# Two tiles, of 250 and 240 nodes, in place of a last tile of 490 in a two-layer graph network

## The chip, the cores and the metric

One core of a Trainium2 chip runs the whole program. The metric is device time in microseconds, the median of several executions. TensorE is PE, VectorE is DVE, ScalarE is ACT, GpSimd is POOL, and SyncE is SP, which here issues most DMAs.

## The reference

6,250 nodes of 128 features, 100,000 edges of 8 types, two layers. Edges come sorted by target; targets are `floor(6250 u^2)` of uniform `u`, so late nodes have fewer edges each than early ones.

```python
h = relu(layernorm(x)); h = relu(h @ proj_w.T + proj_b)
for l in range(2):
    trans = einsum('nh,tdh->tnd', h, edge_W[l])       # 8 types
    agg = segment_sum(trans[edge_type, src], dst)     # over sorted targets
    gi, gh = agg @ wih[l].T + bih[l], h @ whh[l].T + bhh[l]
    r, z = sigmoid(i_r + h_r), sigmoid(i_z + h_z)
    n = tanh(i_n + r * h_n)
    h = relu((1 - z) * n + z * h)
out = x + h @ out_w.T + out_b
```

## The kernel before

**Nodes in tiles.** The state `hT` and the edge sums `acc` lie on 128 partitions (features) with one column per node. Nodes are worked on in 12 tiles of 480 (four chunks of 120 rows) and a last one, `LATE`, of 490 (five chunks of 98). A prologue normalizes `x` on POOL (L613), turns and projects it on PE (L961, L968), and writes each tile as three bf16 parts to a node table in memory (SP, L519). A tile's store waits for DVE's last part (L1391).

**Edges in groups.** 782 groups of 128 edges; four groups are a slot, four slots a round, 49 rounds. Of each layer's early groups (160 in layer 0, 192 in layer 1) the sums are made from counts of edges instead. For every other group POOL issues one indirect gather (L635) that brings 128 rows of the table. For each slot PE multiplies the gathered rows by one-hots of target and type (L1159; L1180 for the narrow windows of early rounds), ACT copies the sums out of PSUM (L857, L880, L883), PE multiplies them by the eight type weights (L1167, L1253), and DVE adds each group's window of 24 columns to `acc` (L1740) and makes the one-hots of the next round (L1662). Gathered rows lie in 6 places, so POOL may be six slots ahead of PE.

**Tiles inside rounds.** As targets are sorted, a tile's sums are complete once the targets have passed its end. `schedule` (L1574) works out on the chip in which round each tile begins, at most one per round, and every engine reads the flag and the tile's number (`round_tile`, L433). Under the flag, `piece` (L478, a branch on the engine) puts parts of the tile's gated update between the parts of the round: on PE the products r and hn (L1057), in (L1063), z (L1067) and the turning into rows or the output product (`to_rows`, L1071); on ACT sigmoid, tanh, relu and copies (L784 to L809); on DVE the steps of `before_tanh` (L1486), `new_state` (L1497) and the rests of the bf16 parts or the final add (`left_rows`, L1515; `last_part`, L1532).

**The end of a layer.** Tile 12, the last, is never begun in a round. The last round has three slots of four groups and one of two. Its slots 2 and 3 share one type product of six groups (L1253, into `end_ps`), and DVE adds six windows behind it. Every engine then tests `first < LATE` (whether tiles or passes are left, which they are not here), jumps over that code, and runs the last tile of 490 columns. In layer 0 its rows are stored (SP, L559), and POOL's first gather of layer 1 waits for that store. In layer 1 its rows are the last of the output (L588).

**Start of the program.** ACT and DVE both wait for the four small bias loads (`bias_in`), the last of them `out_b` broadcast to all rows: ACT ahead of its first square root (L717), DVE ahead of the sums of biases (L1397), which stand ahead of the first scales.

## Time and profile before

| what | value |
|---|---|
| median of 3 runs | 1636.12 us (1635.45 to 1638.14) |
| the profiled execution | 1632.83 us |
| its span | 1630.9 us, 32,387 instructions |
| PE busy | 1408.7 us (86%), mean granted clock 0.957 |
| POOL busy | 1192.2 us (73%) |
| DVE / ACT busy | 802.0 us (49%) / 497.2 us (30%) |
| chain that ended last | PE 35%, POOL 30%, issue 13%, DVE 9%, DMA 9% |

The busy share of PE says little of what a cut is worth: it is an average over stages with different limits. The order to read in is: which engine works without a pause that another one causes, where that engine does wait, and what the chain of waits holds at these places. Times in rows are from the start of the span.

### The profile page before, as it was taken

The numbers are of one execution on the slowest core, as the hardware profiler recorded it, in microseconds if no ns is written. First come the engines' busy times: TensorE is split into PE (matmuls) and PEld (weight loads), VectorE is DVE, ScalarE is ACT, GpSimd is POOL, SyncE is SP. The second block draws the span as 40 slices with busy tenths as digits, with TensorE's granted clock in tenths as the row PEclk, the third lists the DMA queues.
The fourth block names the chain that finished last, engine by engine and source line by source line (L and its number), as shares of the span: only waits on it lengthen the run. The fifth ranks groups of instructions, "written<-read, shape, count | busy, mean of one in ns | idle before, by whom it ended". The sixth has DMA issues, their size and how long they took to land.

```text
span 1630.9 us, 32387 instructions
## 1 busy us (share of the span) xinstructions
PE 1408.7 (86%) x10419; PEld 997.1 (61%) x10420; DVE 802.0 (49%) x3340; ACT 497.2 (30%) x946; POOL 1192.2 (73%) x1278
## 2 busy tenths in 40 slices
PE   6689998999998868988875999999999987898886
PEld 4456665666565646766653656656656555677765
DVE  7877372735442356566444223323624225555544
ACT  5353251716153123333221111111716212222222
POOL 7577777777777777777745777777777777777773
PEclk9799999999999989999897999999999988999989
DMA  7725849384754433333325898886354473333331
GB/s 167 193 79 158 274 132 302 102 280 131 251 183 112 132 87 96 96 95 95 95 60 178 277 308 280 302 264 181 80 164 113 129 175 102 90 97 89 89 86 50
DMA packets 183251, 251.84 MB, mean 154 GB/s; under 512 B 24302, under 2 KB 156555, under 8 KB 183115
## 3 DMA queue, kind: packets, MB, share of 16 engines
q0 software_dynamic: 58176, 119.22, 26.5%
q1 hardware_dynamic: 122948, 130.73, 25.8%
q8 instruction: 78, 1.28, 0.3%
q10 hardware_dynamic: 1991, 0.13, 0.1%
q14 instruction: 58, 0.48, 0.1%
HBM read 211.87 MB, written 38.12 MB: 153 GB/s over the span
## 4 chain that ended last, share of the span: by engine, by line
PE 35%; POOL 30%; issue 13%; DVE 9%; DMA 9%; ACT 2%; DVEq 2%; ACTq 0%; SPq 0%; POOLq 0%
POOL gath L635 30%; PE ps L1116 6%; PE ps L1093 6%; PE ps L1188 5%; PE ps L1053 5%; DMA gath<-node_table,srcT 5%; PE ps L1180 4%; PE ps L1167 3%; PE ps L1159 3%; DMA blocks<-node_table 2%; DMA kept_counts<-counts 2%; DVE acc L1760 1%; DVE work L1618 1%; DVE acc L1740 1%; ACT counts L832 1%
## 5 line engine op out<-in xcount | busy, mean ns | idle before, releaser
L635 POOL DMA_INDIRECT gath<-node_table,srcT x1212 | 1157.5, 955 | 406.7 <-issue 360.0
L1760 DVE TENSOR_TENSOR acc<-ps,acc 128x16 f32 x864 | 150.6, 174 | 549.5 <-PE ps L1188 425.2
L1116 PE MATMUL ps<-counts,blocks 128*128 128x504 f16 (+3 forms) x1764 | 388.8, 372 | 10.3 <-DMA blocks<-node_table 9.6
L894 ACT COPY sums_sb<-ps 128x512 f32<-128x512 f32 x216 | 126.2, 585 | 610.4 <-PE ps L1180 592.5
L1116 PEld LDWEIGHTS ps<-counts,blocks 128*128 128x128 bf16 x1764 | 168.3, 98 | 182.2 <-DMA blocks<-node_table 17.9
L1180 PE MATMUL ps<-onehot,gath 128*128 128x128 bf16 x2592 | 185.3, 223 | 61.8 <-DMA gath<-node_table,srcT 55.8
L1180 PEld LDWEIGHTS ps<-onehot,gath 128*128 128x128 bf16 x2592 | 164.1, 100 | 105.1 <-DMA gath<-node_table,srcT 71.0
L1188 PE MATMUL ps<-sums_sb,wT 128*128 128x128 f32 x1728 | 219.9, 282 | 9.3 <-ACT sums_sb L894 9.3
L1188 PEld LDWEIGHTS ps<-sums_sb,wT 128*128 128x128 f32 x1728 | 209.6, 196 | 18.1 <-ACT sums_sb L894 11.3
L1093 PE MATMUL ps<-work 128*128 128x392 bf16 x983 | 193.8, 331 | 22.1 <-DVE work L1618 9.8
L832 ACT CAST counts<-ps 128x392 f16<-128x392 f32 x429 | 186.3, 497 | 65.1 <-PE ps L1093 53.1
L1167 PEld LDWEIGHTS ps<-sums_sb,wT 128*128 128x128 f32 x1344 | 162.2, 198 | 17.6 <-issue 11.2
L1697 DVE TENSOR_SCALAR onehot<-iota_n,narrow_code 128x132 bf16<-128x132 bf16 x864 | 172.1, 272 | 0.1
L1167 PE MATMUL ps<-sums_sb,wT 128*128 128x96 f32 x1344 | 165.3, 280 | 7.5 <-ACT sums_sb L880 5.5
L1093 PEld LDWEIGHTS ps<-work 128*128 128x128 bf16 x983 | 86.1, 98 | 110.1 <-issue 48.6
L1740 DVE TENSOR_TENSOR acc<-ps,acc 128x24 f32 x348 | 63.6, 183 | 181.9 <-PE ps L1167 129.6
L1159 PE MATMUL ps<-onehot,gath 128*128 128x192 bf16 x1044 | 106.5, 257 | 35.2 <-DMA gath<-node_table,srcT 26.9
L1159 PEld LDWEIGHTS ps<-onehot,gath 128*128 128x128 bf16 x1044 | 92.4, 102 | 60.4 <-issue 40.7
L1053 PE MATMUL ps<-hT,wT 128*128 (+1 forms) x156 | 89.2, 659 | 22.7 <-DVE work L1519 10.2
L857 ACT COPY sums_sb<-ps 128x768 f32<-128x768 f32 x80 | 62.8, 797 | 145.9 <-PE ps L1159 126.4
L1616 DVE TENSOR_SCALAR work<-iota_h,lo_place 128x384 bf16<-128x384 f16 (+8 forms) x192 | 91.5, 477 | 14.6 <-PE ps L1093 14.3
L1662 DVE TENSOR_SCALAR onehot<-iota_b,code 128x192 bf16<-128x192 bf16 x352 | 85.1, 305 | 0.0
(201 smaller groups left out, 795.8 us busy)
## 6 DMA issues: line engine op xcount, KB each, us to landing
blocks<-node_table SPq DMA_DIRECT2D x84, 672.0 KB, 5.3
kept_counts<-counts SPq DMA_DIRECT2D x28, 882.0 KB, 8.2
counts<-kept_counts SPq DMA_DIRECT2D x28, 882.0 KB, 8.4
gath<-node_table,srcT POOLq DMA_INDIRECT x1212
node_table<-gath SPq DMA_DIRECT2D x12, 360.0 KB, 3.6
node_table<-work SPq DMA_DIRECT2D x12, 360.0 KB
counts<-in_x_dram SPq DMA_DIRECT2D x1, 2880.0 KB
out_dram<-counts SPq DMA_DIRECT2D x12, 240.0 KB
```

What stands on the lines that cost most here:

```text
L635: nc.gpsimd.indirect_dma_start(out=gath[:, b, j, :], out_offset=None, in_=tables[l], in_offset=bass.IndirectOffsetOnAxis(ap=index, axis=0) ...
L832: act.copy(counts[:, :, at:at + T], unit_ps[u % 3].rearrange("p (a t) -> p a t", t=T)) \
L894: act.copy(n_sb[:, b // 2, b % 2 * BG:(b % 2 + 1) * BG, :], narrow_sums[b % 2]) \
L1053: last = nc.tensor.matmul(to[:, 0:columns(i)], wT[:, w + (s - 1) * G3 + g, :], of[:, cols], start=start and at == part[0], stop=stop and a ...
L1093: last = nc.tensor.matmul(unit_ps[u % 3], hot_lo[:, at:at + GE], hot_hi[:, g % HI_SPACE, :], start=(g == COUNTED[u][0]), stop=(g == COUNTE ...
L1116: last = nc.tensor.matmul(head_ps[:, 0:COLS[share]], blocks[:, j % 2, at, part * H:(part + 1) * H], counts[:, a, 0:COLS[share]], start=(i ...
L1159: last = nc.tensor.matmul(sums[b % 2][:, j // 2, j % 2, :], gath[:, place, j, part * H:(part + 1) * H], onehot[:, b, j, :], start=(part == ...
L1167: last = nc.tensor.matmul(win_ps[b % 2][:, 0:groups * WIN].rearrange("p (g w) -> p g w", g=groups), wT[:, W_EDGE + l * T + t, :], s_sb[:, ...
L1180: last = nc.tensor.matmul(narrow_sums[b % 2][:, j, :], gath[:, i % PLACES, j, part * H:(part + 1) * H], onehot[:, b, j, 0:NCODES], start=( ...
L1188: last = nc.tensor.matmul(narrow_ps[q].rearrange("p (g w) -> p g w", g=2 * BG), wT[:, W_EDGE + l * T + t, :], n_sb[:, q, :, t * NARROW:(t ...
L1697: last = nc.vector.tensor_scalar(onehot[:, b, j, 0:NCODES_MADE], iota_n[:, :, 0:NCODES_MADE // CODE_ROWS], narrow_code[:, ds(group - HEADS ...
L1760: nc.vector.tensor_tensor(win, narrow_ps[q][:, g * NARROW:(g + 1) * NARROW], win, ALU.add) \
```

## The change

1. The last 490 nodes become two tiles: `MID`, 250 nodes (two chunks of 125), and `END`, 240 (two chunks of 120). Their buffers lie side by side: MID in columns 0 to 249 of the work tiles, END from column 256; MID in row chunks 0 and 1, END in 2 and 3.
2. MID may begin in the last round, under that round's flag: `schedule` counts it there and only there, after all other tiles, if the round's first target is at least 6,010. Its pieces are put between the parts of the last round on PE, ACT and DVE.
3. In the last round, slot 2 gets its own type product, ahead of the last slot's sums; the last slot's two groups get another, and DVE adds them apart. The h parts of END's r and z come behind slot 2's sums, and wait for slot 1's windows to be added.
4. Behind the last round each engine tests `first > LATE` and falls into END's code; the code for what may be left (which now has MID and END too) is the other branch, behind it. END's hn product stands ahead of the wait for the last adds, and in layer 1 its bias add in the last round.
5. In each round with a tile DVE takes `left_rows` ahead of slot 3's one-hots, and only `last_part` behind them.
6. In the prologue ACT and DVE wait for `bias_in` later: ACT behind the second square root, DVE behind the second statistics. The last part of `x` comes in two loads, and there are 14 stores per table. ACT's third square root comes one tile earlier.

The core of the diff, helpers and repeated renamings left out:

```diff
-NODE_ROWS, END_ROWS = 120, 98
+NODE_ROWS, MID_ROWS, END_ROWS = 120, 125, 120
+TILE, MID_CHUNKS, END_CHUNKS = NODE_ROWS * TC, 2, 2
...
+MID, END = LATE, LATE + 1
-TILES = LATE + 1
+TILES = LATE + 2
...
+def of_tile(i, usual, mid, end):
+
+    return {MID: mid, END: end}.get(i, usual) if isinstance(i, int) else usual
...
-        end_ps = ps[:, 4, 0:(BG + LAST_GROUPS) * WIN]
+        end_ps = ps[:, 2, 0:LAST_GROUPS * WIN]
-        end_r, end_in, end_hn, end_z = (ps[:, b, 0:END_COLS] for b in (6, 3, 5, 7))
+        end_r, end_in, end_hn, end_z = (ps[:, b, 0:END_COLS] for b in (3, 0, 1, 5))
...
-            sp.dma_start(x_tile(LATE), x[LATE * TILE:N, :].rearrange("(c p) h -> p c h", p=END_ROWS)).then_inc(x_in[-1], 16)
+            for i in (MID, END):
+                sp.dma_start(x_tile(i), x[tile_cols(i), :].rearrange("(c p) h -> p c h", p=rows_of(i))).then_inc(x_in[-1], 16)
...
@@ scalar: the prologue, the last round, the last tile
-            act.wait_ge(bias_in, 64)
             deviations(0)
             relu_yT(0)
             deviations(1)
+            act.wait_ge(bias_in, 64)
...
+                def gates_mid(s):
+                    gate_r(s, MID)
+                    gate_n(s, MID)
...
+                        if begin is not None and b == 0:
+                            piece(act, begin, gates_mid, l + 1)
+                        elif begin is not None and b == 1:
+                            piece(act, begin, gate_z, l + 1, MID)
+                        elif begin is not None and b == 2:
+                            piece(act, begin, new_h, l + 1, MID)
+                        elif begin is not None and l + 1 < L:
+                            piece(act, begin, new_rows, l + 1, MID)
...
@@ tensor: the last round, the last tile
                 def end_types(k):
                     pe.wait_ge(es[l]["sums_copied"], k + (3 + 3))
-                    pe.wait_ge(es[l]["acc_added"], (k + 3) * BG)
...
-                def last_round(k, places, begun=None):
+                def last_round(k, places, begin=None):
                     sum_by_code(k, places[0][0], 0, places[0][1])
+                    if begin is not None:
+                        piece(pe, begin, gates_mid, k, l + 1)
                     by_type(k, 0)
                     sum_by_code(k, places[1][0], 1, places[1][1])
-                    if begun is not None:
-                        pe.wait_ge(st[l + 1]["rem_done" if l + 1 < L else "out_done"], begun + 1)
-                        end_gates_h()
+                    if begin is not None:
+                        piece(pe, begin, gate_z, l + 1, MID)
                     by_type(k, 1)
                     sum_by_code(k, places[2][0], 2, places[2][1])
+                    if begin is not None:
+                        pe.wait_ge(es[l]["acc_added"], (k + 4) * BG)
+                        end_gates_h()
+                    by_type(k, 2)
                     sum_by_code(k, places[3][0] - 16 * (BG - LAST_GROUPS), 3, places[3][1], LAST_GROUPS)
+                    if begin is not None:
+                        piece(pe, begin, to_rows, l + 1, MID)
                     end_types(k)
+
+                def last_tile(s):
+
+                    gate(s, 2, end_hn, END, "h")
+                    pe.wait_ge(es[l]["acc_added"], (BATCHES + 2) * BG)
+                    pe.wait_ge(head_added, added_after(l))
+                    gate(s, 0, end_r, END, "i", start=False).then_inc(st[s]["r_ready"], 1)
+                    pe.sem_inc(st[s]["hn_ready"], 1)
+                    gate(s, 2, end_in, END, "i").then_inc(st[s]["in_ready"], 1)
+                    gate(s, 1, end_z, END, "i", start=False).then_inc(st[s]["z_ready"], 1)
+                    to_rows(s, END)
...
-                with pe.If(first < LATE):
+                with pe.If(first > LATE):
+                    last_tile(s)
+                with pe.Else():
...
@@ vector: the prologue, the rounds, the last round
             variances(0)
+            scales(0)
+            step(statistics(*NORM_PARTS[1]))
+            variances(1)
             dve.wait_ge(bias_in, 64)
...
-            scales(0)
-            step(statistics(*NORM_PARTS[1]))
-            variances(1)
...
-                step(nc.vector.tensor_copy(may_end[:, MAY:ROUNDS - 1], ones_row[:, 0:ROUNDS - 1 - MAY]))
+                step(nc.vector.tensor_copy(may_end[:, MAY:], ones_row[:, 0:ROUNDS - MAY]))
+                nc.vector.memset(tile_end[:, LATE:], float(MID_END))
+                step(nc.vector.tensor_scalar(ended[:, 0:ROUNDS - 1], ended[:, 0:ROUNDS - 1], float(LATE), None, ALU.min))
...
                         add_windows(k, g0, b)
+                        if b == 3:
+                            piece(dve, begin, left_rows, l + 1, tile)
                         one_hots(g0 + ROUND, b)
...
-                        elif b == 3:
-                            piece(dve, begin, state_parts, l + 1, tile)
+                        elif b == 3 and l + 1 < L:
+                            piece(dve, begin, last_part, l + 1, tile)
...
+                        if begin is not None and b == 0:
+                            piece(dve, begin, before_tanh, l + 1, MID)
+                        elif begin is not None and b == 2:
+                            piece(dve, begin, new_state_mid, l + 1)
+                        elif begin is not None and b == 3:
+                            piece(dve, begin, left_rows, l + 1, MID)
-                        if b < 2:
+                        if b < SLOTS - 1:
                             add_windows(k, g0, b)
                         else:
-                            add_windows(k, g0, b, BG if b == 2 else LAST_GROUPS, end_ps[:, (b - 2) * BG * WIN:])
+                            add_windows(k, g0, b, LAST_GROUPS, end_ps)
...
-                with dve.If(first < LATE):
+                with dve.If(first > LATE):
+                    last_tile(s)
+                with dve.Else():
```

PE in the last round of layer 1, from slot 0's sums (`onehot,gath`) through the types (`sums_sb,wT`) to the branch; before:

```order
L1159 MATMUL ps<-onehot,gath 128x192 x12
L1167 MATMUL ps<-sums_sb,wT 128x96 x8
L1159 MATMUL ps<-onehot,gath 128x192 x12
L1272 REGISTER_ALU
L1053 MATMUL ps<-hT,wT 128x490 x2
L1167 MATMUL ps<-sums_sb,wT 128x96 x8
L1159 MATMUL ps<-onehot,gath 128x192 x18
L1253 MATMUL ps<-sums_sb,wT 128x144 x8
L1300 COMPARE_AND_BRANCH
```

and with the change, from slot 1's sums on (ahead of it MID's r, hn and in, four products of 250 columns and a branch at either end, now stand between slot 0's sums and its types):

```order
L1207 MATMUL ps<-onehot,gath 128x192 x12
L509 COMPARE_AND_BRANCH
L1101 MATMUL ps<-hT,wT 128x250
L1101 MATMUL ps<-acc,wT 128x250
L509 UNCONDITIONAL_BRANCH
L1215 MATMUL ps<-sums_sb,wT 128x96 x8
L1207 MATMUL ps<-onehot,gath 128x192 x12
L1101 MATMUL ps<-hT,wT 128x240 x2
L1215 MATMUL ps<-sums_sb,wT 128x96 x8
L1207 MATMUL ps<-onehot,gath 128x192 x6
```

The h parts of the last tile moved from ahead of slot 1's types to ahead of slot 2's, which are a product of their own now; the last sums follow them.

DVE at the end of layer 1, from the last window on; before, the branch is followed by the code of further passes, and the last tile stands some 200 rows later:

```order
L1740 TENSOR_TENSOR acc<-ps,acc 128x24
L1827 COMPARE_AND_BRANCH
L1829 UNCONDITIONAL_BRANCH
L1662 TENSOR_SCALAR onehot<-iota_b,code 128x192 x16
L1674 TENSOR_SCALAR group_rows<-group_rows,woff 1x784
```

with the change:

```order
L1807 TENSOR_TENSOR acc<-ps,acc 128x24
L1914 COMPARE_AND_BRANCH
L1554 SCALAR_TENSOR_TENSOR work<-ps,bias,work 128x240
L1558 TENSOR_TENSOR work<-ps,work 128x240
L1564 TENSOR_TENSOR work<-hT,work 128x240
L1566 TENSOR_SCALAR work<-work 128x240
L1569 TENSOR_TENSOR work<-work 128x240
L1571 TENSOR_TENSOR work<-work 128x240
L1588 TENSOR_TENSOR counts<-ps,counts 120x256
L1914 UNCONDITIONAL_BRANCH
```

The last tile's instructions moved to directly behind the branch, and the jump over the other code to behind them.

## Rows read from the trace of the kernel before

**Rows 1.** Lines by form, POOL: count, busy and mean, idle before and its causes.
```profile
L635 POOL DMA_INDIRECT gath<-node_table,srcT x1212 | 1157.5, 955 | 406.7 <-issue 360.0 <-DMA node_table<-work 27.0 <-DMA node_table<-gath 11.1
```

**Rows 2.** Timeline of POOL: start, length, operation; first and last gather of each layer.
```profile
54.91 1.21 POOL L635 DMA_INDIRECT gath<-node_table,srcT  x1 [11.13 <-DMA node_table<-gath]
...
838.28 0.95 POOL L635 DMA_INDIRECT gath<-node_table,srcT  x1 [0.30 <-issue]
...
866.20 0.95 POOL L635 DMA_INDIRECT gath<-node_table,srcT  x1 [26.98 <-DMA node_table<-work]
...
1606.99 0.95 POOL L635 DMA_INDIRECT gath<-node_table,srcT  x1 [0.30 <-issue]
```

**Rows 3.** Timeline, the start: ACT's first square root.
```profile
11.34 0.21 ACT L717 ACTIVATE blocks<-blocks 120x12 f32<-120x12 f32 x1 [3.62 <-DMA outb<-in_L_gnn_out_b_dram]
```

**Rows 4.** Timeline, last round of layer 0.
```profile
832.26 0.68 DVE L1519 TENSOR_TENSOR work<-ps,work 120x512 f32<-120x512 f32 x1
...
833.50 0.79 ACT L880 COPY sums_sb<-ps 128x768 f32<-128x768 f32 x1
...
834.34 3.18 PE L1167 MATMUL ps<-sums_sb,wT 128*128 128x96 f32 x16 [4.65 <-ACT sums_sb L880]
...
838.83 1.84 PE L1053 MATMUL ps<-hT,wT 128*128 128x490 f32 x4
...
840.50 1.92 PE L1167 MATMUL ps<-sums_sb,wT 128*128 128x96 f32 x16
...
842.26 1.65 PE L1159 MATMUL ps<-onehot,gath 128*128 128x192 bf16 x18
...
844.15 0.48 ACT L883 COPY sums_sb<-ps 128x384 f32<-128x384 f32 x1
...
844.68 2.23 PE L1253 MATMUL ps<-sums_sb,wT 128*128 128x144 f32 x16 [0.78 <-ACT sums_sb L883]
...
848.57 0.50 DVE L1740 TENSOR_TENSOR acc<-ps,acc 128x24 f32 x2 [0.40 <-DVE acc L1740]
```

**Rows 5.** Windows there: length, PE, PEld, DVE, ACT, POOL busy (count), PEclk, DMA share, GB/s.
```profile
828.00:834.30 6.30, 1.69 (x19) 1.45 (x17) 4.60 (x18) 1.90 (x3) 4.72 (x5) 1.00 0.31 81
834.30:838.30 4.00, 3.96 (x23) 3.90 (x24) 0.38 (x4) 0.00 (x0) 2.86 (x4) 0.58 0.64 166
```

**Rows 6.** Chain of waits behind layer 0's last add: start, length, what.
```profile
849.08 2.81 issue
851.96 0.74 DVE work L1491
...
856.20 0.62 ACT work L800
856.87 1.31 PE ps L1078 x5
...
860.54 0.84 DVE work L1534
861.40 3.90 DMA node_table<-work
```

**Rows 7.** Timeline, last round of layer 1 and the tail.
```profile
1601.69 2.02 PE L1167 MATMUL ps<-sums_sb,wT 128*128 128x96 f32 x16 [0.89 <-ACT sums_sb L880]
1602.12 0.68 DVE L1525 TENSOR_TENSOR counts<-ps,counts 120x512 f32 x1
...
1610.33 0.67 PE L1159 MATMUL ps<-onehot,gath 128*128 128x192 bf16 x6 [1.21 <-DMA gath<-node_table,srcT]
...
1619.02 0.82 DVE L1483 TENSOR_TENSOR counts<-counts,outb 98x640 f32<-98x640 f32 x1 [3.06 <-issue]
...
1624.65 2.45 PE L1080 MATMUL ps<-wT,work 128*98 128x128 f32 x10 [5.55 <-ACT work L800]
...
1627.14 0.82 DVE L1525 TENSOR_TENSOR counts<-ps,counts 98x640 f32<-98x640 f32 x1 [3.19 <-PE ps L1080]
```

**Rows 8.** Timeline, PE's first sums of layer 1.
```profile
873.47 1.46 PE L1180 MATMUL ps<-onehot,gath 128*128 128x128 bf16 x12 [15.30 <-DMA gath<-node_table,srcT]
```

262 lines of the change are left out of this document (143 added, 119 removed).

## The prediction

> **What bounds the kernel now.** I read three views, in this order: the grouped lines of POOL, POOL's timeline, and the chain of waits around the two layer ends. The first is to show that one engine feeds everything: 1,212 indirect gathers of 955 ns, with 360.0 of the 406.7 us of idle time "issue", the 0.30 us that follows each gather [rows 1]. Only two other waits are long, 11.1 us at the start and 27.0 us between the layers. So POOL issues one gather about each 1.25 us and never waits for a buffer. The timeline gives the four corners [rows 2]: first gather at 54.91 us; last of layer 0 at 838.28 (ending 839.23); first of layer 1 at 866.20; last at 1606.99 (ending 1607.94). The span of 1630.9 us is therefore: start 54.9, stream 784.3, boundary 27.0, stream 741.7, tail 23.0. The change leaves both streams at 622 and 590 gathers, so it can only move the start, the boundary and the tail. Work inside a round that is not the last costs nothing while the stream covers it.
>
> **Start.** ACT's first root waits 3.62 us, until 11.34, for the broadcast of `out_b` [rows 3], and DVE's sum of biases, ahead of the first scales, waits for it too. Now both engines wait for it after their first norm work, so the first scales, the second statistics and the normalizing run some 1.6 to 1.8 us earlier, and projection, turning and stores follow them one behind the other. Against it stand a fourteenth tile, whose fixed parts go through PE, ACT and DVE once more, and a second small load of `x` on SP's queue ahead of the edge arrays. The split itself also shortens the drain, since what empties the pipeline is half as wide. I take **-1.4 us**; the ends are -2.2 (the wait and half a drain) and +1.0 (no x in time, one more tile).
>
> **Prices of narrower operations.** DVE took 0.68 us for 512 columns and 0.82 for 640 [rows 4, 7]: 1.1 ns a column. ACT took 0.48 for 384 and 0.79 for 768 [rows 4]: 0.8 ns a column. Four 490-column passes, two products, took 1.84 us on PE [rows 4], so a product of 240 costs about 0.40 at the full clock.
>
> **The last round of layer 0.** Before, PE idled 4.65 us until ACT's copy at 833.50, because ACT first finished the rows of tile 11, whose rests DVE left until 832.26, behind a set of one-hots [rows 4]. The granted clock was 1.00 up to 834.3 and 0.58 in the next 4 us [rows 5], and the eight type products took 3.18 us there, against 1.92 at 840.50 [rows 4]. Now DVE takes the rests ahead of the one-hots (about 0.8 us earlier), and PE begins tile 12 at about 832.1: r, hn and in, four products of 250 columns, 1.7 us, in time in which it idled. z adds 0.8, the h parts of the last tile 0.8 in place of 1.84. What is new in series: the h parts now wait for slot 1's sums (the banks are reused), so behind the third slot's sums come about 0.3 us of waiting, 0.8 of h parts and 1.9 of its own types; then the last sums (0.55), the turning of tile 12 (0.3), ACT's copy (0.48), and the last types, 48 columns, which I price by the weight loads at 1.8 against 2.23 for 144 columns [rows 4]. Then two adds of slot 3 follow, 0.50 us [rows 4], and not six behind one product, which took four times that. Walked through, the last add ends at 847.7 if the clock holds and 848.6 if PE runs the first 4 us at half, against 849.08. I take **-0.9**, ends -2.0 and +1.5.
>
> **From the last add to the first gather of layer 1**, 849.08 to 866.20, 17.1 us [rows 2, 6]. DVE stands 2.81 us in "issue", waiting for nothing that the profile shows: it jumps over the code of the untaken branch. Now the last tile is the branch that is fallen into, and what is left there is the r product (0.40), the sigmoid (0.46) and hand-offs, some 1.35: -1.45. Six DVE operations from 851.96 to 856.20 lose 250 columns each (one at half price): -1.5. The relu loses 0.2. Five turns of 1.31 become two: -0.75. Copy, rest, copy, rest, 640 to 256 columns: -1.5. The store, 3.90 for 367.5 KB, is halved; between 3.9 and the 2.94 us that the tail's 245 KB take to the end [rows 7] I take 3.2: -0.7. Sum **-6.1**, ends -7.0 and -4.5. The jump is not gone: it now lies behind the last tile, ahead of layer 1's one-hots. PE waited for the gathered rows until 873.47, 7.3 us after the first gather [rows 8], and the one-hots are wanted only then, which covers it; uncovered it would cost 2.8.
>
> By the Trainium skill (Runtime: NRT & Kernel Launch, "Instruction fetch mechanics") a taken branch out of the two loaded blocks forces a fetch. The 2.81 us agree in kind; by that rule the moved jump costs as much again where DVE is waited for, which would make the sum 2.8 us smaller. For the store the skill's fit (DMA: Bandwidth & Descriptors, "Anatomy of one DMA": 2.0 us plus bytes at 436 GB/s) would give back only 0.4 us of the 0.7, and the sum would be 0.3 us smaller.
>
> **The tail.** In layer 1 PE was not late: types at 1601.69, the final sums at 1610.33, waiting 1.21 us for the last gather [rows 7]. There the new work lies on PE's path. Tile 12 can begin only when tile 11's output has left its bank (1602.12 plus 0.68, now about 0.8 earlier, 1602.0); its r and hn, the sigmoid and in come before the types of slot 0, which start at about 1604.0 instead of 1601.7. The h parts give 1.0 back, the types of slot 2 and the wait for slot 1 take 2.2, fewer adds and narrower types give 2: the last add ends at about 1617.0 against 1615.95. That is **+1.0**, ends -0.3 and +2.5. Behind it, 14.95 us: the jump of 3.06 and 0.74 of the bias add, which is now done in the round, become 1.35 (-2.45); six DVE operations -1.5; relu -0.2; ten passes of the output product, 2.45, become four (-1.45); the last add -0.4; the store and the end, 2.94, I leave. Sum **-6.0**, ends -6.5 and -4.0.
>
> **Sum:** -1.4 - 0.9 - 6.1 + 1.0 - 6.0 = -13.4 us. From the profiled execution's 1632.83 that is 1619.4; the median of the runs shown, 1636.12, stands 3.3 us above it, so I forecast **1622.7 us** as a median.
>
> **Rivals.**
> 1. *The last round eats half of it.* Each piece of tile 12 stands in PE's queue ahead of sums and types: r waits for ACT, in for r, z for DVE, the h parts for slot 1. If each hand-off costs a microsecond more than walked, or PE runs both rounds at half clock, each layer loses 3 to 4 us: 1629 to 1632. For it: 3.18 against 1.92 us for the same types. Against: in the rounds before, the same pieces stand in the same places without such gaps.
> 2. *The start gives nothing or loses*, by the extra load and tile: 1624 to 1625.5. The last `x` part might land after DVE wants it. Within the range.
> 3. *Slower: tile 12 does not begin in the last round.* Its flag is set only if round 48's first target is at least 6,010. If not, every engine takes the other branch: the jump of 3 us stays, tile 12 (some 10.5 us by the same prices) and then the last tile (11) run in series behind the last add, 8 us more per layer: about 1651. Against: targets are sorted, 6250 u squared, and the 98,304th of 100,000 is expected at 6,040; tile 11 ran in round 47 as the rule wants, so tile 12 passes with some 30 nodes to spare. It decides at that one number.
> 4. *A branch at each new piece stalls* like the jump: five pieces on DVE, 3 us each, would eat everything: 1637 to 1653. The same pieces stand in every earlier round with a tile, and show no such gap, so this is unlikely. The Trainium skill's rule (same page and section) would count only branches whose target is not loaded; a piece's lies on the next row.
>
> **Chances.** What a measurement here can tell from no change is about 0.2%, 3.3 us. Forecast with rival 2 inside it: 0.83. Rival 1: 0.10. Rivals 3 and 4: 0.02 each; the rest lies below the range. Faster 0.95, same 0.03, slower 0.02. The range, 1618.0 to 1629.0, takes in the term bounds without adding all the ends on one side.
>
> **What the next profile would show.** First gather near 53.5; POOL's wait between the layers near 20 instead of 27.0; last gather to the end near 18 instead of 23; no 3 us of issue on DVE behind the last add; tile 12's 250-column operations between the sums of the last round. It would be wrong if POOL gained idle time inside a layer, if the last add came more than 2 us later after the last gather than before, or if DVE's 250-column operations stood behind the last adds.

## The result, and the profile after

The changed kernel took **1628.19 us** (median of 6 runs, 1627.74 to 1631.17) against 1636.18 for the kernel before (6 runs on the same chip, 1635.45 to 1638.14): a ratio of 0.9957, 95% interval 0.9946 to 0.9968. By the medians that is -8.0 us, by the ratio -7.0 [-8.8, -5.2]. The forecast was -13.4. The profiled execution took 1627.82 us, with a span of 1626.0.

The span splits at the same corners as [rows 2]. POOL in the profile after, the grouped line first (count, busy and mean, idle before and its causes), then the timeline at the four corners:

```profile
L667 POOL DMA_INDIRECT gath<-node_table,srcT x1212 | 1159.0, 956 | 402.0 <-issue 360.0 <-DMA node_table<-work 22.3 <-DMA node_table<-gath 10.9
```
```profile
56.52 1.31 POOL L667 DMA_INDIRECT gath<-node_table,srcT  x1 [10.87 <-DMA node_table<-gath]
...
840.70 0.95 POOL L667 DMA_INDIRECT gath<-node_table,srcT  x1 [0.31 <-issue]
...
863.97 0.95 POOL L667 DMA_INDIRECT gath<-node_table,srcT  x1 [22.32 <-DMA node_table<-work]
...
1605.76 0.95 POOL L667 DMA_INDIRECT gath<-node_table,srcT  x1 [0.30 <-issue]
```

The first line is that of [rows 1] again, but for one cause: the wait between the layers fell from 27.0 to 22.3. The issue total is the same 360.0, so the streams still run without a pause. With the two last adds (849.08 and 1615.95 before, 853.60 and 1617.24 after) the corners give five stretches:

| stretch, us | before | after | difference | forecast |
|---|---|---|---|---|
| start, to the first gather | 54.9 | 56.5 | +1.6 | -1.4 |
| layer 0, end of the last gather to the last add | 9.8 | 12.0 | +2.1 | -0.9 |
| last add to the first gather of layer 1 | 17.1 | 10.4 | -6.8 | -6.1 |
| layer 1, end of the last gather to the last add | 8.0 | 10.5 | +2.5 | +1.0 |
| last add to the end | 15.0 | 8.8 | -6.2 | -6.0 |

The two stretches behind the last adds came as forecast. The other three, forecast at -1.3 together, took +6.2. In the first of them, and ahead of the other two in the last rounds, TensorE's granted clock fell to half. First the start: windows of the profile after (length, then busy time and count of PE, PEld, DVE, ACT and POOL, then PEclk, DMA share, GB/s):

```profile
30.00:32.00 2.00, 1.26 (x9) 1.26 (x10) 0.69 (x1) 1.37 (x3) 2.00 (x6) 0.87 0.69 165
32.00:34.00 2.00, 2.00 (x5) 0.75 (x4) 0.35 (x1) 0.59 (x1) 2.00 (x5) 0.50 1.01 328
```

and the second of these windows before:

```profile
32.00:34.00 2.00, 2.00 (x13) 1.32 (x12) 1.41 (x3) 1.58 (x4) 2.00 (x6) 1.00 1.01 333
```

1.00 is the level of 2.4 GHz, 0.50 that of 1.2; before, the clock was 1.00 in both windows. What led there is a chain through four engines, by their timelines in the profile after:

```profile
25.09 0.22 ACT L749 ACTIVATE blocks<-blocks 125x24 f32<-125x24 f32 x1 [2.11 <-DVE blocks L1432]
...
26.86 0.69 DVE L1453 TENSOR_TENSOR gath<-ps,gath 120x512 bf16<-120x512 f32 x1 [1.80 <-ACT gath L764]
...
28.95 5.20 POOL L645 TENSOR_SCALAR blocks<-counts,blocks 120x128 f32<-120x128 f32 x12 [2.73 <-DVE blocks L1443]
...
30.74 0.63 PE L1012 MATMUL ps<-ident,blocks 120*128 120x120 f32 x4 [2.10 <-POOL blocks L645]
31.81 1.80 PE L1019 MATMUL ps<-blocks,wT 128*128 128x480 f32 x2
```

ACT's third square root, which the change put one tile earlier, waits 2.11 us for DVE's variances. ACT's copies for tile 0 (L764) stand behind it in ACT's queue, DVE's last part of tile 0 (L1453) waits 1.80 us for them, and DVE's third scales (L1443) stand behind that. So POOL normalizes the third part late, PE waits for it, and restarts at half clock: the product of 480 columns takes 1.80 us.

In layer 0 the half clock fell on both of the last two rounds, each time behind a wait of PE. PE's timeline of the profile after, at tile 11's sums and at tile 12's first gates, and windows of it behind each:

```profile
815.60 1.25 PE L1207 MATMUL ps<-onehot,gath 128*128 128x192 bf16 x12 [3.87 <-DMA gath<-node_table,srcT]
...
836.46 0.66 PE L1101 MATMUL ps<-hT,wT 128*128 128x250 f32 x2 [2.56 <-DVE work L1582]
```
```profile
817.65:819.65 2.00, 2.00 (x4) 0.86 (x3) 0.00 (x0) 0.11 (x1) 1.39 (x2) 0.50 0.24 65
...
837.65:839.65 2.00, 2.00 (x7) 1.34 (x5) 0.62 (x2) 0.70 (x2) 1.39 (x3) 0.50 0.53 141
```

The pieces of tile 12 stand between the sums of the last round, as the change says. PE's timeline of the last round of layer 1, which stayed at the full clock, shows what they cost:

```profile
1601.04 0.66 PE L1101 MATMUL ps<-hT,wT 128*128 128x250 f32 x2 [1.49 <-DVE counts L1588]
...
1603.21 1.92 PE L1215 MATMUL ps<-sums_sb,wT 128*128 128x96 f32 x16
...
1610.72 1.08 PE L1101 MATMUL ps<-hT,wT 128*128 128x240 f32 x4 [0.69 <-DVE acc L1807]
1611.63 1.92 PE L1215 MATMUL ps<-sums_sb,wT 128*128 128x96 f32 x16
1613.39 0.66 PE L1207 MATMUL ps<-onehot,gath 128*128 128x192 bf16 x6
1613.89 0.63 PE L1128 MATMUL ps<-wT,work 128*125 128x128 f32 x4
1614.62 1.99 PE L1300 MATMUL ps<-sums_sb,wT 128*128 128x48 f32 x16
```

Slot 0's types run at 1603.21 instead of 1601.69 [rows 7]. The two type products at the end take 1.92 and 1.99 us in place of one of 2.23 [rows 4]. PE, which waited 1.21 us for the last gather before [rows 7], now starts the last sums at 1613.39, 6.7 us behind that gather's end: here the round is bound by PE. In the round ahead the clock had fallen to half in both kernels, before and then after:

```profile
1583.00:1585.00 2.00, 2.00 (x5) 1.07 (x4) 0.00 (x0) 0.80 (x1) 1.70 (x2) 0.50 0.38 100
```
```profile
1582.00:1584.00 2.00, 2.00 (x4) 0.91 (x4) 0.00 (x0) 0.80 (x1) 1.50 (x2) 0.50 0.38 98
```

Behind the last add, by the chain of waits of the profile after (layer 0), there is no jump, and the first product of the last tile follows at once:

```profile
853.41 0.20 DVE acc L1807
853.65 0.69 PE ps L1101 x2
854.36 0.47 ACT work L814
854.92 0.48 DVE work L1554
...
858.18 0.69 PE ps L1126 x2
...
860.20 0.44 DVE work L1597
860.65 2.42 DMA node_table<-work
```

In [rows 6] the same place has 2.81 us of issue, 5 passes at L1078 and a store of 3.90 us. The jump moved behind the last tile, where DVE's and PE's timelines show it covered:

```profile
863.76 0.06 DVE L1771 MEMSET woff<- 128x1 f32 x1 [3.14 <-issue]
...
870.87 1.46 PE L1228 MATMUL ps<-onehot,gath 128*128 128x128 bf16 x12 [12.01 <-DMA gath<-node_table,srcT]
```

### The profile page after: what moved, and what is told of

Its sections match the earlier page's. It is cut to its first block, busy times and chain, and to the rows that moved or that the text cites. A ratio compares the mean times of both kernels' runs of the same rounds, so it can differ in the third digit from the quotient of the medians.

```text
span 1626.0 us, 32603 instructions
## 1 busy us (share of the span) xinstructions
PE 1418.8 (87%) x10472; PEld 1011.1 (62%) x10473; DVE 803.8 (49%) x3362; ACT 500.9 (31%) x959; POOL 1193.6 (73%) x1277
## 4 chain that ended last, share of the span: by engine, by line
PE 36%; POOL 33%; issue 13%; DMA 8%; DVE 7%; DVEq 1%; ACT 1%; SPq 0%; POOLq 0%; PEldq 0%; ACTq 0%
POOL gath L667 32%; PE ps L1164 9%; PE ps L1236 6%; PE ps L1101 5%; PE ps L1141 4%; DMA gath<-node_table,srcT 4%; PE ps L1228 4%; PE ps L1215 3%; PE ps L1207 3%; DMA blocks<-node_table 2%; DVE acc L1827 1%; DVE work L1685 1%; PE ps L1180 1%; DVE onehot L1764 1%; POOL blocks L645 1%
## 5 line engine op out<-in xcount | busy, mean ns | idle before, releaser
L1164 PE MATMUL ps<-counts,blocks 128*128 128x504 f16 (+3 forms) x1764 | 390.2, 373 | 11.2 <-DMA blocks<-node_table 10.8
L1228 PEld LDWEIGHTS ps<-onehot,gath 128*128 128x128 bf16 x2592 | 165.5, 100 | 104.4 <-DMA gath<-node_table,srcT 65.8
L1236 PEld LDWEIGHTS ps<-sums_sb,wT 128*128 128x128 f32 x1728 | 210.4, 196 | 18.2 <-ACT sums_sb L936 11.2
L1207 PE MATMUL ps<-onehot,gath 128*128 128x192 bf16 x1044 | 111.4, 263 | 43.5 <-DMA gath<-node_table,srcT 35.4
L1207 PEld LDWEIGHTS ps<-onehot,gath 128*128 128x128 bf16 x1044 | 95.1, 104 | 69.7 <-issue 40.8
L1101 PE MATMUL ps<-hT,wT 128*128 (+2 forms) x168 | 92.8, 640 | 13.9 <-DVE counts L1588 6.1
L1683 DVE TENSOR_SCALAR work<-iota_h,lo_place 128x384 bf16<-128x384 f16 (+8 forms) x192 | 91.0, 474 | 13.4 <-PE ps L1141 13.3
```

What stands on the lines that cost most here:

```text
L1101: last = nc.tensor.matmul(to[:, 0:columns(i)], wT[:, w + (s - 1) * G3 + g, :], of[:, cols], start=start and at == part[0], stop=stop and a ...
L1164: last = nc.tensor.matmul(head_ps[:, 0:COLS[share]], blocks[:, j % 2, at, part * H:(part + 1) * H], counts[:, a, 0:COLS[share]], start=(i ...
L1207: last = nc.tensor.matmul(sums[b % 2][:, j // 2, j % 2, :], gath[:, place, j, part * H:(part + 1) * H], onehot[:, b, j, :], start=(part == ...
L1228: last = nc.tensor.matmul(narrow_sums[b % 2][:, j, :], gath[:, i % PLACES, j, part * H:(part + 1) * H], onehot[:, b, j, 0:NCODES], start=( ...
L1236: last = nc.tensor.matmul(narrow_ps[q].rearrange("p (g w) -> p g w", g=2 * BG), wT[:, W_EDGE + l * T + t, :], n_sb[:, q, :, t * NARROW:(t ...
```

## The experiments

Theory: the two jumps and the narrow last tile give what was forecast behind the last adds; the start loses by the third root; the last rounds lose by more work on PE and by its half clock. Rivals: the start loses by its extra loads, stores or tile; the last rounds lose by the order of END's products or by their split. In all experiments each engine also bounds the tile number that it loads, in a round and behind the last one, by one register operation (`tile & 15`); e1 and e7 have that alone. They ran in five groups (e1 to e4, e5 to e8, e9 to e11, e12 and e13, e14 and e15), each beside its own runs of the kernel before, so between groups the ratios compare, not the medians. Stretches are those of the table above, from one profiled execution each; "e4 +" means that the edit is made on e4.

| kernel | start | layer 0 round | behind it | layer 1 round | behind it | ratio [95%] |
|---|---|---|---|---|---|---|
| before | 54.9 | 9.8 | 17.1 | 8.0 | 15.0 | 1 |
| after | 56.5 | 12.0 | 10.4 | 10.5 | 8.8 | 0.9957 [0.9946, 0.9968] |
| e1, after, bounded | 58.2 | 12.1 | 11.0 | 10.3 | 9.0 | 0.9950 [0.9937, 0.9963] |
| e2, before, fall-through | 54.8 | 12.5 | 15.6 | 8.0 | 12.4 | 0.9993 [0.9984, 1.0002] |
| e3, after, jump back | 56.8 | 12.5 | 12.7 | 10.2 | 10.5 | 0.9986 [0.9976, 0.9996] |
| e4, after, root as before | 52.9 | 13.3 | 10.1 | 10.2 | 9.0 | 0.9938 [0.9923, 0.9953] |
| e5, e4 + h parts last | 53.8 | 13.1 | 10.8 | 11.2 | 9.0 | 0.9930 [0.9917, 0.9943] |
| e6, e4 + store by ACT | 54.1 | 10.9 | 10.9 | 10.3 | 8.5 | 0.9938 [0.9925, 0.9951] |
| e7, before, bounded | 55.5 | 12.5 | 16.4 | 8.2 | 14.8 | 1.0002 [0.9993, 1.0010] |
| e8, e5 + types first | 54.8 | 15.1 | 10.7 | 10.6 | 8.9 | 0.9955 [0.9943, 0.9968] |
| e9, e5 + last sums first | 54.3 | 11.2 | 10.5 | 9.2 | 8.8 | 0.9933 [0.9918, 0.9948] |
| e10, e5 + one product | 54.7 | 11.9 | 10.2 | 10.7 | 8.9 | 0.9944 [0.9932, 0.9957] |
| e11, e9 + 20 and 8 | 53.9 | 8.5 | 10.7 | 9.2 | 8.8 | 0.9920 [0.9908, 0.9933] |
| e12, before + 20 | 53.3 | 12.3 | 17.0 | 8.3 | 14.8 | 1.0000 [0.9991, 1.0009] |
| e13, e4 + bias waits back | 56.8 | 13.4 | 10.0 | 10.3 | 8.8 | 0.9934 [0.9919, 0.9949] |
| e14, before + 11 and 14 | 55.1 | 8.2 | 16.5 | 8.0 | 14.8 | 0.9973 [0.9964, 0.9982] |
| e15, e9 + 11 and 8 | 54.2 | 7.6 | 10.7 | 7.6 | 9.0 | 0.9894 [0.9874, 0.9915] |

**e1 and e7, the two kernels again, with the bound.**

```
-            return begin, tile
+            return begin, bounded(eng, tile, LATE - 1)
```

> The changed kernel with one addition that every later run shares: each engine bounds the tile number that it loads for a round with one register operation. Theory: register operations lie beside waits, so 1628.2 us (1627 to 1629.5) and the corners of the changed kernel's profile (first gather 56.5, between the layers 22.3, behind the last gather 19.3). Rival: the addition shows on the path, at least +2 us. A second profile also tells which of the misses repeat: TensorE's half clock at the start (its projections at 1.80 us in 32 to 34 us) and in the gates of tile 11 (1.86 us instead of 1.0 at 816 us); if they are chance, one or both are gone and layer 0's last gather to last add comes back from 11.95 to about 10.2 us.

> The kernel before with the bounded tile number alone. Theory: the profiled execution that the prediction started from was a lucky one in layer 0's last round, where TensorE kept its full clock in the gates of tile 11 (1.00 and 0.97 us each): here they run at half clock as in the run of the fall-through (its 2 us windows at 814 to 818 us show 0.50), and last gather to last add of layer 0 is 12.5 us and not 9.84; span 1632 to 1635, time 1636 us within 1. Rival: the fall-through brought that loss with it, and this kernel shows 9.8 us there.

Ratios of 0.9950 and 1.0002: the bound costs nothing, and both misses of the change repeat in e1 (58.2 and 12.1). But e7 took 12.5 us in layer 0's round and not 9.8. The windows tell why, first those of before and then those of e7:

```profile
816.00:818.00 2.00, 2.00 (x16) 1.66 (x15) 0.00 (x0) 0.59 (x1) 1.39 (x3) 1.00 0.26 71
...
838.00:840.00 2.00, 2.00 (x12) 1.42 (x11) 0.53 (x3) 0.80 (x1) 0.95 (x1) 0.90 0.34 87
```
```profile
816.00:818.00 2.00, 2.00 (x4) 0.93 (x3) 0.00 (x0) 0.02 (x1) 1.51 (x2) 0.50 0.28 75
...
838.00:840.00 2.00, 2.00 (x11) 2.00 (x11) 0.00 (x0) 0.00 (x0) 1.69 (x2) 0.50 0.87 219
```

In the execution that the prediction read, tile 11's gates (816 to 818) ran at full clock and the last round partly; in e7 neither did. The wait of PE ahead of these gates was the same, here before and then in e7:

```profile
813.09 1.17 PE L1159 MATMUL ps<-onehot,gath 128*128 128x192 bf16 x12 [2.88 <-DMA gath<-node_table,srcT]
```
```profile
813.83 1.16 PE L1163 MATMUL ps<-onehot,gath 128*128 128x192 bf16 x12 [2.90 <-DMA gath<-node_table,srcT]
```

The same code has both, so one execution gives no base for this stretch.

**e2 and e3, the jump alone.** e2 gives the kernel before the fall-through, e3 takes it from the kernel after; both shown for DVE, the same on PE and ACT.

```
-                with dve.If(first < LATE):
+                with dve.If(first >= LATE):
+                    last_tile(s)
+                with dve.Else():
```
```
-                with dve.If(first > LATE):
-                    last_tile(s)
-                with dve.Else():
+                with dve.If(first < LATE + 1):
...
-                    last_tile(s)
+                last_tile(s)
```

> The kernel before (with the bounded tile number) and one part of the change alone: the last tile's code stands in the If's own branch, so that it is fallen into, and the rare code behind Else. Theory: what was gained behind the last add is partly the 2.8 us in which each engine fetched past the skipped code, so 2.8 us per layer: 1636.2 - 5.6 = 1630.6 us (1629 to 1632), last add to first gather of layer 1 17.1 -> 14.3, last add to end 14.95 -> 12.1. Rival: a jump that is not taken costs the same, or the stall moves to the jump over Else and is still on the path: 1636 us, and the two stretches unchanged.

> The changed kernel with that one part undone: the last tile of 240 stands behind the If as before and is jumped to. Theory: +2.8 us per layer, 1628.2 + 5.6 = 1633.8 us (1632 to 1635.5), so that the small last tile keeps about 3.5 us per layer for itself behind the last add. Rival: the smaller tile alone carries the gain and the jump none: 1628.2 us within 1.

e2 shortened the two stretches behind the last adds by 1.1 (16.7 to 15.6, the mean of before and e7) and 2.4 us (14.8 to 12.4), the runs by 1.1 (between 2.6 less and 0.3 more); e3 lengthened them by 2.2 and 1.7, the runs by 5.6 against e1. The runs of e2 thus bear out only part of the 3.5 us of its profile; those of e3 agree with the 3.9 of its own within their intervals. In e3 PE jumps too, ahead of its first product, and DVE's wait ends with ACT's sigmoid of that product; here PE and DVE of e3 in layer 1:

```profile
1621.56 0.80 PE L1103 MATMUL ps<-hT,wT 128*128 128x240 f32 x2 [1.72 <-issue]
```

```profile
1623.76 0.47 DVE L1554 SCALAR_TENSOR_TENSOR work<-ps,bias,work 128x240 f32<-128x240 f32 x1 [3.29 <-ACT work L818]
```

In e2 DVE waits there for ACT too, but 1.01 us:

```profile
1620.21 0.73 DVE L1503 SCALAR_TENSOR_TENSOR work<-ps,bias,work 128x490 f32<-128x490 f32 x1 [1.01 <-ACT work L788]
```

So, by the profiles, of the 12.2 us gained behind the last adds the fall-through gives 3.5 to 3.9 in both layers together, and the narrower tile, with what of it moved ahead, the other 8.3 to 8.7. By the Trainium skill (Runtime: NRT & Kernel Launch, "Instruction fetch mechanics") a taken branch out of the loaded blocks has to fetch its target first. The runs agree in kind; their size of it on DVE is 2.81 and 3.06 us of issue before [rows 6, 7] and 3.14 after.

**e4, the third root.**

```
-                if i == STAT_TILES:
+                if i == STAT_TILES + 1:
                     deviations(2)
```

> The changed kernel with ScalarE's third set of square roots back at the place before (one tile later). Theory: at the new place they wait 2.1 us for VectorE with the copies of the first tiles queued behind them, TensorE runs dry for 2.7 us and falls to half its clock; undone, the first gather comes 1 to 2 us earlier than 56.5 and the time is 1626.7 us (1626 to 1627.5). Rival 1: the landing of x and the fourteenth store on SyncE set the start, and the first gather stays within 0.4 us of 56.5, 1628.2 us. Rival 2: later roots let VectorE and GpSimd run dry in turn: first gather later, 1629 to 1630 us.

The first gather came at 52.9, and the runs took 2.9 us less than e1's by the medians, 2.0 by the ratios, whose intervals overlap. The chain shown above is gone: no wait at the root, POOL's third normalizing at 27.02 instead of 28.95, and the clock at 1.00 in the window that had 0.50. ACT, DVE, PE and the window of e4:

```profile
24.97 0.22 ACT L753 ACTIVATE blocks<-blocks 125x24 f32<-125x24 f32 x1
```
```profile
24.86 0.68 DVE L1457 TENSOR_TENSOR gath<-ps,gath 120x512 bf16<-120x512 f32 x1
```
```profile
28.82 0.63 PE L1016 MATMUL ps<-ident,blocks 120*128 120x120 f32 x4 [1.43 <-POOL blocks L649]
```
```profile
32.00:34.00 2.00, 2.00 (x13) 1.44 (x12) 2.00 (x4) 1.66 (x5) 2.00 (x6) 1.00 1.00 327
```

Over all profiles: with the root early the first gather starts at 57.2 (3 of them, 56.5 to 58.2), with the root late and the bias waits as in the change at 54.1 (8, 52.9 to 54.8), in the code before at 54.7 (5, 53.3 to 55.5). All three with the root early show a clock of 0.50 or 0.51 between 32 and 34 us, all the others 1.00. The profiles of the first two groups do not overlap, and that shows the cause; the times by themselves do not.

**e6 and e13, the rest of the start** (on e4): the last store of the table issued by ACT, and the waits for the biases back where they were (shown for ACT; on DVE the wait and the sums of biases stand ahead of the first scales again).

```
-            for i in range(TILES):
+            for i in range(END):
                 store(i, i % TABS)
...
+            act.wait_ge(st[0]["lo_done"], TILES)
+            act.dma_start(tables[0][tile_cols(END), :] ...
```
```
+            act.wait_ge(bias_in, 64)
             deviations(0)
...
             deviations(1)
-            act.wait_ge(bias_in, 64)
```

> The kernel with the third roots late, and the table store of the last tile issued by ScalarE instead of SyncE. Theory: SyncE issues the fourteen stores about 1 us apart and is a microsecond behind VectorE at the end, so the fourteenth tile costs a store's issue: first gather 1 us earlier than 52.9, 1625.9 - 1.0 = 1624.9 us. Rival: the way of the rows to memory sets the time (7.5 us from the last part to the first gather) and not the queue that issues them: first gather within 0.3 us, 1625.9 us.

> The kernel with the third roots late (e4), and ScalarE's and VectorE's waits for the broadcast of out_b back ahead of the first norm work, as before the change. Theory: the forecast's positive part of the start is right: the first root goes from 9.4 back to 11.3 us, the rest follows one behind the other, and the first gather comes 1 to 1.8 us later than the 54.1 that seven profiles with the new waits and late roots average: 55.1 to 55.9 us. Rival: the later parts of x land when they land, and only the first two tiles move: first gather within 0.5 us of 54.1.

e6: 54.1, and the same ratio as e4, so the queue that issues the last store does not set the start. e13: 56.8 in its profile, 2.7 later, where ACT's root waits 5.10 us for the broadcast; but a ratio of 0.9934 against 0.9938. The profile speaks for the later waits, the times can't tell, and it stays open. Against the code before (54.7) e13 differs at the start only by the split of the last tile, so its 56.8 would put the split at 2.1 us, rival 2's mechanism; but the broadcast landed later in e13 than in any profile of the code before (first root at 12.67, there 11.34 to 11.96), and one profile can't part the two.

**e5, e8, e9 and e10, the order and the split of the last round.** e5 puts the h parts of END behind its types; on e5, e8 puts slot 0's types ahead of tile 12's gates, e9 slot 2's types behind the last sums, and e10 joins the last two type products into one of 144 columns, as before the change.

```
                     sum_by_code(k, places[2][0], 2, places[2][1])
-                    if begin is not None:
-                        pe.wait_ge(es[l]["acc_added"], (k + 4) * BG)
-                        end_gates_h()
                     by_type(k, 2)
...
                     end_types(k)
+                    if begin is not None:
+                        pe.wait_ge(es[l]["acc_added"], (k + 4) * BG)
+                        end_gates_h()
```
```
+                    by_type(k, 0)
                     if begin is not None:
                         piece(pe, begin, gates_mid, k, l + 1)
-                    by_type(k, 0)
```
```
-                    by_type(k, 2)
                     sum_by_code(k, places[3][0] - 16 * (BG - LAST_GROUPS), 3, places[3][1], LAST_GROUPS)
+                    by_type(k, 2)
```
```
-        end_ps = ps[:, 2, 0:LAST_GROUPS * WIN]
+        end_ps = ps[:, 4, 0:(BG + LAST_GROUPS) * WIN]
...
-                    by_type(k, 2)
```

> The kernel of the run before (third roots late) with TensorE's state parts of the last tile's gates moved from ahead of the types of slot 2 to behind the last types. Theory: in the last round TensorE is busy to its end, so what stands in its queue there is paid in full: in the changed kernel's trace these parts wait 0.32 and 0.69 us for VectorE's adds of slot 1 and take 0.91 us, so the last add comes 1.2 us earlier in layer 0 and 1.6 us in layer 1, and behind the last types the parts lie beside VectorE's last adds: 1625.9 - 2.7 = 1623.2 us (1622.4 to 1624.2), last gather to last add of layer 1 10.24 -> 8.7 us. Rival: the landing of the last gathers or ScalarE's copy takes the place of the removed work: under 1 us, 1625.4 us.

> The kernel of e5 with the types of slot 0 ahead of tile 12's gates in the last round instead of behind them. Theory: TensorE sits idle for 2.56 us in layer 0 and 1.49 us in layer 1 until VectorE has finished the tile before; the types (1.92 us) fill that time but for ScalarE's copy, so the last add comes about 1 us earlier in layer 1 and 1 to 2 us in layer 0, where the drop to half clock behind the idle time may go as well: 1623.2 - 2.5 = 1620.7 us (1619.8 to 1622.2). Rival: tile 12 is the chain that ends last, and what delays its gates delays the round: no gain over e5, or a loss of up to 1.9 us.

> e5 (third roots late, state parts of the last tile behind) with one product of the change put back: the types of slot 2 stand behind the last sums again. Theory: in e5 what the state parts left free was taken by a wait of 0.89 us of those types for ScalarE's copy of their sums; the last sums (0.50 us) need no copy of slot 2 and fill it, so from the first gates of tile 12 to the last add 15.58 -> 15.0 us in layer 1, and the time is 0.5 to 1 us below e5's, 12.5 us below the kernel before. Rival: the last gathers land too late for that and TensorE waits for them instead: 15.6 us, the same time as e5.

> e5 with the types of the last two slots in one product of 144 columns behind the last sums, as in the kernel before, and VectorE's rests of tile 12 ahead of the six adds. Theory: the product of both takes 2.2 us against 1.9 + 2.0 us, but six adds (2.0 us) instead of two (0.5) follow it, and it waits for ScalarE's copy of the last sums, which stands behind tile 12's relu: last add 0.3 to 0.6 us later per layer, time 0.5 to 1 us above e5's, 10.8 us below the kernel before. Rival: TensorE's 1.7 us more for two products is what layer 1's last round lost: last add 1 us or more earlier per layer, 13.5 us below the kernel before.

The times tell none of e5, e9 and e10 from e4. From tile 12's first gates to the last add of layer 1 took 15.83 us in e4, 15.58 in e5, 14.71 in e9 and 16.30 in e10; against e4 the ratios of the last three are -1.3, -0.8 and +1.0 us, within their intervals. So the order takes 1.1 us of layer 1 by e9's profile, which its times do not confirm. What the h parts leave is refilled by the wait for ACT's copy of slot 2's sums. PE in e5, and then in e9:

```profile
1608.21 2.02 PE L1219 MATMUL ps<-sums_sb,wT 128*128 128x96 f32 x16 [0.89 <-ACT sums_sb L918]
```
```profile
1606.87 2.02 PE L1219 MATMUL ps<-sums_sb,wT 128*128 128x96 f32 x16 [0.39 <-ACT sums_sb L918]
```

e10's joined product comes with a wait of 2.00 us for ACT in tile 12's rests, so nothing speaks for joining it again. e8 lost 4 us against e5: ACT has tile 11's rows ahead of that copy in its queue and waits 2.90 us for DVE there, PE waits 4.21 us for the copy, and the types run at half clock (3.73 us where the full clock takes 1.92):

```profile
836.58 3.73 PE L1219 MATMUL ps<-sums_sb,wT 128*128 128x96 f32 x16 [4.21 <-ACT sums_sb L918]
```

**e11, e12, e14 and e15, TensorE's clock in the last two rounds.** They add products of no use, into a free bank, where PE waits: behind the first sums of the last round but one, and of the last round.

```
+                def warm(times):
+                    for _ in range(times):
+                        nc.tensor.matmul(ps[:, 7, 0:H], wT[:, 0, :], wT[:, 1, :], start=True, stop=True)
...
+                    if isinstance(n, int):
+                        warm(20)
...
                     if begin is not None:
+                        warm(8)
                         piece(pe, begin, gates_mid, k, l + 1)
```

> e9 with products of no use on TensorE while it waits: 20 of 128 columns behind the first sums of the round ahead of the last, 8 behind the first sums of the last round, into a bank that is free there. Theory: the misses in the last rounds beyond the order of work are TensorE's half clock in the gates of tile 11 and 12, which follows 2.5 to 4 us in which it stands idle; kept busy it holds 1.00 in these windows, the last sums are no longer late, last gather to last add goes from 13 to about 10.5 us in layer 0 and from 11 to about 9.5 in layer 1, and the time is 3 to 4 us below e9's, 15.5 to 16.5 us below the kernel before. Rival: the clock falls there whatever TensorE did before, and the products only lie in the way: the same stretches as e9 or up to 1 us more.

> The kernel before with the 20 products of no use on TensorE behind the first sums of the round ahead of the last, and nothing else. Theory: the forecast's base for layer 0's last round, 9.84 us from the last gather to the last add, was read from an execution in which TensorE happened to keep its full clock in tile 11's gates; made to keep it, this kernel shows 9.8 us (9.4 to 10.2) there instead of the 12.5 of the two other profiles of the same code, and the time is 2 to 3 us below the kernel before. Rival: 9.84 had another cause, and the stretch stays at 12 to 12.5 us, the time within 1 us of before.

> The kernel before with 11 products of no use (2.6 us) behind the first sums of the round ahead of the last and 14 (3.3 us) behind the first sums of the last round, nothing else: in the run with 20 they took 4.66 us, longer than TensorE waits there, and the half clock fell on the last round instead. Theory: the scatter of layer 0's last round (9.84 and 12.5 us with the same code) is TensorE's clock in these two places together; with 1.00 in both the last gather to the last add is 9.3 us or less (8.3 to 9.6), and the time 2 to 4 us below the kernel before. Rival: the clock is a symptom, and the stretch stays at 12 us, or at 9.84, with the clock at 1.00.

> e11 with 11 in place of 20 products of no use in the round ahead of the last. Theory: 20 took 4.66 us where TensorE waits 3.9 us in layer 0 and 2.7 us in layer 1, and delayed the second sums by 0.5 and 1.7 us; 11 take 2.6 us and fit, so layer 1's last add comes about 1.2 us earlier (last gather to last add 9.18 -> 8.0 us), layer 0's stays at 8 to 8.5, the time is 1 to 1.5 us below e11's, 14.5 to 15 us below the kernel before. Rival: the shorter stretch does not hold the clock, the half clock is back in tile 11's gates and the time is e9's, 11 to 12 us below the kernel before.

In e11 the clock stood at 1.00 in every window of both rounds, and layer 0's stretch fell from 11.2 (e9) to 8.5 us. e12, with products in the round before the last alone, gained nothing: tile 11's gates got their 1.00, but the half clock then fell on the last round, behind PE's wait there, and its 4.66 us of products ran past the wait that they were to fill. PE in e12:

```profile
807.54 4.66 PE L1240 MATMUL ps<-wT 128*128 128x128 f32 x40
...
833.28 3.73 PE L1171 MATMUL ps<-sums_sb,wT 128*128 128x96 f32 x16 [4.65 <-ACT sums_sb L884]
```

e14, with shorter ones in both rounds of the kernel before, had 1.00 in every window of both rounds, 8.2 us in layer 0, and 4.4 us less in the runs (2.9 to 5.9). Its windows, to be held against those of before and e7:

```profile
816.00:818.00 2.00, 2.00 (x12) 1.36 (x11) 0.00 (x0) 0.66 (x1) 1.57 (x2) 1.00 0.28 75
...
836.00:838.00 2.00, 2.00 (x23) 2.00 (x22) 0.54 (x3) 0.00 (x0) 1.39 (x3) 1.00 0.83 220
```

e15 fits them to the change: 2.65 and 1.98 us of products. The gathers' wait of 3.92 us in e9 is then 1.36 us of idle time, and nothing is late. PE in e9, and in e15:

```profile
811.71 2.10 PE L1211 MATMUL ps<-onehot,gath 128*128 128x192 bf16 x12 [3.92 <-DMA gath<-node_table,srcT]
```
```profile
810.08 2.65 PE L1288 MATMUL ps<-wT 128*128 128x128 f32 x22
...
814.09 1.16 PE L1211 MATMUL ps<-onehot,gath 128*128 128x192 bf16 x12 [1.36 <-DMA gath<-node_table,srcT]
...
830.53 1.98 PE L1288 MATMUL ps<-wT 128*128 128x128 f32 x16
```

Both layers' rounds then take 7.6 us. **e15 beats both kernels**: 1621.86 us beside 1638.31 for the kernel before, a ratio of 0.9894 [0.9874, 0.9915]; against the change's 0.9957 that is about 10 us less. Beside e9 the gain is 6.4 us by the ratios and 5.1 by the two rounds of the profiles; the medians (1622.24 and 1621.86) do not show it, but the two ran in different groups, whose runs of the kernel before differ by 4.4 us (1633.88 and 1638.31).

## Why the prediction was right about the sign and wrong about the size

By means over the profiles of like code the difference is +2.4 (start), +0.7, -6.2, +2.2, -6.0: -6.9 us, against -7.0 by the ratio and -8.0 by the medians. The forecast's -13.4 missed in three terms.

1. **Start, -1.4: the step that failed.** The prediction priced the later bias waits and the split, and passed over the third part of the prologue's edit: ACT's third root one tile earlier. The later waits moved ACT's first root as priced, from 11.34 [rows 3] to 9.53. But the prediction did not follow the third root into ACT's queue, where a wait of 2.11 us holds back the copies of tile 0, and with them DVE, POOL and PE. It costs 3.1 us of the start (57.2 against 54.1) and 2.0 to 2.9 in the runs of e4. Undone, the start is 0.6 us under the code before, inside the scatter of the profiles: of the -1.4 no more than that is seen. Rival 2 had the sign, with another mechanism and too small a price.
2. **Layer 0's last round, -0.9: the base failed.** It was read from one execution in which the clock was at half for only part of a round. The code before takes 9.8, 12.5 and 12.5 us (before, e2, e7), 11.6 in the mean; after, e1 and e3 to e6 take 10.9 to 13.3, 12.3 in the mean. e6's 10.9 is the same scatter in the changed code: in its last round the clock stayed at 1.00, behind a wait of 2.66 us. The low base would also account for 2.7 of the 3.3 us by which the profiled execution lay under its median. With the clock held up, the stretch is 8.2 in the code before (e14) and 7.6 in e15, so the clock costs some 3.5 us in either code (11.6 to 8.2, and 11.2 in e9 to 7.6). Whether the change as it stands gains its 0.9 at a full clock is not shown: e15 has the late root and e9's order as well.
3. **Layer 1's last round, +1.0: the right mechanism, mis-sized.** It measured +2.2 (8.0 to 8.2 before, 10.2 to 10.5 after), inside its end of +2.5. The round is now bound by PE. Counted from the end of the last gather, slot 0's types began 0.4 us later than in the walk, and the way from them to the last add took 14.0 us (1603.21 to 1617.24), not 13.0: the last types, priced at 1.8, took 1.99, and the h parts waited 0.69, not 0.3. Part of the loss is again the clock of the round ahead, which the code before covers (8.0 in before, 8.0 in e14 with the clock held) and the new one does not: in the profiles e9's order gives 1.1 us of the stretch back (10.2 to 9.2), and the clock held on top of it (e15) another 1.6.
4. **Behind the last adds, -6.1 and -6.0: right,** at -6.2 and -6.0. The jump, the narrow operations and the turns came about as priced; the store came to 2.42 us, where I took 3.2. It fell by 1.5 us, not by the 0.4 of the Trainium skill's fit in the prediction, which that page gives for DMAs that GpSimd issues, while SP issues this one. The walk gave the fall-through 1.45 and 2.45 us net, the second with the bias add of 0.74 in it; e2 gives it 1.1 and 2.4, e3 2.2 and 1.7. The moved jump was covered, as forecast: DVE is through it at 863.76, PE has its gathered rows at 870.87, and the 2.8 us that it would cost where DVE is waited for did not come.
5. **Rivals.** Rival 1 came true in part: 1.6 us over the forecast in layer 0 and 1.2 in layer 1, where it had 3 to 4 in each. Of its two causes it was the half clock in layer 0; in layer 1 the waits of 0.69 and 1.49 us at the pieces are hand-offs. Rivals 3 and 4 did not occur: the 250-column products lie between the sums of the last round in both layers, and no gap of 3 us stands at a piece. One sign that the prediction gave for being wrong is there in the profile, in both layers: the last add came more than 2 us later behind the last gather (+2.1 and +2.5).

What stays open: whether the later bias waits give anything (e13), and how often each of the two clock patterns of layer 0 falls on a run, since a run without a profile shows only its mean clock. That the clock is the cause in these rounds is shown by e14 against the code before (layer 0) and by e15 against e9 (both layers): the products do nothing but fill waits, and with them the clock and the stretches come back.

## What to carry to other kernels

Follow each moved instruction into the queue of its own engine, and ask what stands behind it there while it waits: the cheapest line of this change (one root, 0.22 us) cost the most. Do not take the base of a stretch from one execution when its rows show TensorE at both levels of its clock; hold the clock first, then compare. And where a stretch ends in serial work on TensorE, its idle time just ahead is not free: two short runs of useless products, fitted into the waits, took about 6 us off e9 (0.9933 to 0.9894), nearly what the whole change gave.

## What the runs showed of the hardware

- The granted clock fell to 0.50 behind waits of PE: 3.87 us ahead of tile 11's sums in the profile after, 2.56 us ahead of tile 12's gates. The next 3 to 6 us of work then ran wholly or partly at half clock, with the same types at 3.73 us and not 1.92. Where 1.36 us of the wait were left (e15), it stayed at 1.00. The Trainium skill (TensorE: Matmul & The Clock Gate, Part 1) says that the throttled clock is the default and activity releases it; e11, e14 and e15 agree, with 1.00 in every window of both rounds.
- The same code shows different spells of half clock from one execution to the next (9.8 or 12.5 us for the same work): behind waits of 2.88 and 2.90 us the clock stayed at 1.00 in before and fell to 0.50 in e7.
- A jump over the untaken branch costs DVE about 3 us of issue (2.81 and 3.06 before, 3.14 after), but only 1.1 to 2.4 us of a serial stretch: without it DVE waits for ACT there, 1.01 us in e2. PE's own jump took 1.72 us in e3.
- A narrower product need not be a faster one: sixteen products with their weight loads took 1.99 us at 48 columns in the change (1.88 in e9), 1.92 at 96 and 2.23 at 144. That the weight loads set this price is an inference; no run parts them.
